# Mixer layer: parts of normalisation and softplus moved from VectorE to ScalarE and GpSimd, time-step products one step later

### What does this kernel compute?

```python
xn = (h - mean(h)) / sqrt(var(h) + 1e-5)          # h: [64, 113, 256]
gate = sigmoid(xn @ W2 + b2)                      # [64, 113, 512]
u = sigmoid(causal_depthwise_conv(xn @ W1 + b1, conv_w, conv_b))
xp = u @ x_proj_w                                 # 64 time-step rows, 16 B, 16 C
delta = softplus(xp[..., :64] @ dt_proj_w + dt_proj_b)
dA = exp(delta[..., None] * A)                    # 16 states, A = -exp(A_log)
dBu = delta[..., None] * B[:, :, None, :] * u[..., None]
state = dA_t * state + dBu_t                      # over 113 positions
y_t = sum_n(state * C_t)
h = h + ((y + u * D_skip) * gate) @ Wo + bo
```

### What was edited?

The normalisation becomes four ScalarE passes, xn = rstd * h + shift, with shift = -mean * rstd; GpSimd makes both numbers, and adds epsilon. ScalarE copies the time-step rows to SBUF, and makes w - 1 in place behind Ln. GpSimd subtracts e from it; VectorE keeps the two last operations of softplus, in slots 27 and 29 instead of 26 and 27. The time-step products and the transposes come one slot later.

```diff
-                 19: "DT0", 20: "DT1", 21: "DT2", 22: "DT3", 23: "XT0", 24: "XT1"}
+                 20: "DT0", 21: "DT1", 22: "DT2", 23: "DT3", 24: "XT0", 25: "XT1"}
 # GpSimd
                 if i == 18:
-                    pool.wait_ge(d_ln, q * 3 + 3)
-                    pool.tensor_tensor(rstd[0:T, :], veps[0:T, :], half[0:T, :], ALU.pow).then_inc(g_rstd, 1)
+                    pool.wait_ge(d_ln, q * 2 + 2)
...
+                    pool.tensor_tensor(shift[0:T, :], mv[0:T, :, 0], half[0:T, 2 * QUAD:3 * QUAD], ALU.mult).then_inc(g_rstd, 1)
+                    pool.tensor_tensor(rstd[0:T, :], mv[0:T, :, 1], half[0:T, QUAD:2 * QUAD], ALU.add).then_inc(g_rstd, 1)
+                    pool.wait_ge(g_rstd, q * 4 + 2)
+                    pool.tensor_tensor(rstd[0:T, :], rstd[0:T, :], half[0:T, 0:QUAD], ALU.pow).then_inc(g_rstd, 1)
+                    pool.wait_ge(g_rstd, q * 4 + 3)
+                    pool.tensor_tensor(shift[0:T, :], shift[0:T, :], rstd[0:T, :], ALU.mult).then_inc(g_rstd, 1)
...
-                if i in (27, 28):
+                if i in (28, 30):
...
                     pool.tensor_tensor(du[b][:, r], delta[b][:, r], u[b][:, r], ALU.mult).then_inc(g_du, 1)
+                if i in (26, 28):
+                    r = (i - 26) // 2
+                    part = slice(2 * r, 2 * r + 2)
+                    pool.wait_ge(a_sp, q * 8 + 4 * r + 4)
+                    pool.tensor_tensor(absz[:, part], upad[:, part, :, TAPS - 1:], absz[:, part], ALU.subtract).then_inc(g_sp, 1)
 # ScalarE
+                if i in (19, 20):
+                    if i == 19:
+                        act.wait_ge(g_rstd, q * 4 + 4)
+                    for s in (2 * (i - 19), 2 * (i - 19) + 1):
+                        ins = act.activation(xn[0:T, s, :], fresh[0:T, s, :], ACT.Identity,
+                                             scale=rstd[0:T, s:s + 1], bias=shift[0:T, s:s + 1])
...
+                if i == 19:
+                    made(w, "XP")
+                    act.activation(dts, pp[0:RANK, 0:C], ACT.Copy).then_inc(a_dts, 1)
...
-                for r in {22: (0,), 23: (0,), 24: (0, 1), 25: (1,)}.get(i, ()):
+                for r in {23: (0,), 24: (0,), 25: (0, 1), 26: (1,)}.get(i, ()):
...
                         act.activation(lnw[:, part], wpart, ACT.Ln).then_inc(a_sp, 1)
+                        act.wait_ge(a_sp, at + 3)
+                        act.activation(wpart, wpart, ACT.Identity, bias=half[:, 2 * QUAD:2 * QUAD + 1]).then_inc(a_sp, 1)
 # VectorE
-                if i == 20:
-                    dve.wait_ge(g_rstd, q + 1)
                     for s in range(QUAD):
-                        ins = dve.tensor_scalar(xn[0:T, s, :], fresh[0:T, s, :], mv[0:T, s, 0:1], rstd[0:T, s:s + 1],
-                                                ALU.subtract, ALU.mult)
...
-                    dve.tensor_copy(dts, pp[0:RANK, 0:C])
...
-                if i in (26, 27):
...
-                    dve.scalar_tensor_tensor(out=absz[:, part], in0=wpart, scalar=-1.0, in1=absz[:, part],
-                                             op0=ALU.add, op1=ALU.subtract).then_inc(d_sp, 1)
+                if i in (27, 29):
+                    r = (i - 27) // 2
...
+                    dve.wait_ge(g_sp, q * 2 + r + 1)
+                    dve.tensor_tensor(lnw[:, part], lnw[:, part], absz[:, part], ALU.subtract).then_inc(d_sp, 1)
```

More of the change, by code:

```diff
@@ L96, in mixer_phase @@
         sel = m.sb("sel", [96, 2 * NS, P], BF16)
-        half = m.sb("half", [P, QUAD])
+        half = m.sb("half", [P, 3 * QUAD])
         patches = m.sb("patches", [P, KTOK, QUAD * ROWS])
@@ L110, in mixer_phase @@
         spare = m.sb("spare", [1, 1])
-        veps = m.sb("veps", [P, QUAD])
         rstd = m.sb("rstd", [P, QUAD])
+        shift = m.sb("shift", [P, QUAD])
         xn = m.sb("xn", [P, QUAD, D])
@@ L144, in mixer_phase @@
         g_rstd = m.sem("g_rstd")
-        d_xn = m.sem("d_xn")
+        a_xn = m.sem("a_xn")
+        a_dts = m.sem("a_dts")
+        g_sp = m.sem("g_sp")
         a_tap = m.sem("a_tap")
@@ L239, in load @@
                     sp.wait_ge(kept, 32 * q)
-                    sp.wait_ge(d_xn, q)
+                    sp.wait_ge(a_xn, q)
                 sp.dma_start(fresh[IMG:T, :, :], quad_of(io["txt"], q)).then_inc(text_in, 16)
@@ L283, in _ @@
         def _(pool):
-            pool.memset(half[:], -0.5).then_inc(consts, 1)
+            pool.memset(half[:, 0:QUAD], -0.5).then_inc(consts, 1)
+            pool.memset(half[:, QUAD:2 * QUAD], EPS).then_inc(consts, 1)
+            pool.memset(half[:, 2 * QUAD:3 * QUAD], -1.0).then_inc(consts, 1)
             pool.memset(sel[:], 0.0).then_inc(consts, 1)
             pool.memset(upad[:, :, :, 0:TAPS - 1], 0.0).then_inc(consts, 1)
-            pool.wait_ge(consts, 3)
+            pool.wait_ge(consts, 5)
             for a in range(3):
@@ L296, in pre_a @@
                 if i == 18:
-                    pool.wait_ge(d_ln, q * 3 + 3)
-                    pool.tensor_tensor(rstd[0:T, :], veps[0:T, :], half[0:T, :], ALU.pow).then_inc(g_rstd, 1)
+                    pool.wait_ge(d_ln, q * 2 + 2)
+                    if not first(q):
+                        pool.wait_ge(a_xn, q)
+                    pool.tensor_tensor(shift[0:T, :], mv[0:T, :, 0], half[0:T, 2 * QUAD:3 * QUAD], ALU.mult).then_inc(g_rstd, 1)
[4 more added lines that the diff above has]
+                    pool.tensor_tensor(shift[0:T, :], shift[0:T, :], rstd[0:T, :], ALU.mult).then_inc(g_rstd, 1)
             def pre_b(i, w, q, b):
@@ L307, in pre_b @@
                         pool.tensor_tensor(u[b][:, j, :, :], u[b][:, j, :, :], tap_out(k, j, b), ALU.add).then_inc(g_conv, 1)
-                if i in (27, 28):
-                    r = slice(2 * (i - 27), 2 * (i - 27) + 2)
-                    pool.wait_ge(d_sp, q * 6 + 3 * (i - 27) + 3)
-                    if i == 27:
+                if i in (28, 30):
+                    r = slice(i - 28, i - 26)
+                    pool.wait_ge(d_sp, q * 4 + (i - 28) + 2)
+                    if i == 28:
                         pool.wait_ge(a_u, q + 1)
                     pool.tensor_tensor(du[b][:, r], delta[b][:, r], u[b][:, r], ALU.mult).then_inc(g_du, 1)
+                if i in (26, 28):
[3 more added lines that the diff above has]
+                    pool.tensor_tensor(absz[:, part], upad[:, part, :, TAPS - 1:], absz[:, part], ALU.subtract).then_inc(g_sp, 1)
             def products(i, q, b):
@@ L361, in _ @@
             act.wait_ge(aconsts, 2)
-            act.wait_ge(consts, 6)
+            act.wait_ge(consts, 8)
             act.wait_ge(dconsts, 2)
@@ L369, in pre_a @@
             def pre_a(i, w, q):
-                if i in (24, 25):
-                    k = i - 24
+                if i in (19, 20):
[4 more added lines that the diff above has]
+                                             scale=rstd[0:T, s:s + 1], bias=shift[0:T, s:s + 1])
+                    if i == 20:
+                        ins.then_inc(a_xn, 1)
+                if i in (25, 26):
+                    k = i - 25
                     made(w, f"XT{k}")
@@ L379, in pre_b @@
                     if j == 0:
-                        act.wait_ge(d_sp, q * 6)
+                        act.wait_ge(d_sp, q * 4)
                     act.activation(upad[:, j, :, TAPS - 1:], pp[:, 0:C].rearrange("p (s t) -> p s t", s=QUAD),
@@ L400, in pre_b @@
                     act.preload_act_table_set("natural_log_exp_and_others")
-                if 20 <= i <= 23:
-                    j = i - 20
+                if i == 19:
+                    made(w, "XP")
+                    act.activation(dts, pp[0:RANK, 0:C], ACT.Copy).then_inc(a_dts, 1)
+                if 21 <= i <= 24:
+                    j = i - 21
                     made(w, f"DT{j}")
@@ L408, in pre_b @@
                         .then_inc(pp_read, 1)
-                for r in {22: (0,), 23: (0,), 24: (0, 1), 25: (1,)}.get(i, ()):
+                for r in {23: (0,), 24: (0,), 25: (0, 1), 26: (1,)}.get(i, ()):
                     part = slice(2 * r, 2 * r + 2)
                     wpart = upad[:, part, :, TAPS - 1:]
-                    at = q * 6 + 3 * r
-                    if (r, i) in ((0, 22), (1, 24)):
+                    at = q * 8 + 4 * r
+                    if (r, i) in ((0, 23), (1, 25)):
                         act.wait_ge(pp_read, use(w, f"DT{2 * r + 1}") + 1)
                         act.activation(absz[:, part], absz[:, part], ACT.Exp, scale=-1.0).then_inc(a_sp, 1)
-                    if (r, i) in ((0, 23), (1, 25)):
+                    if (r, i) in ((0, 24), (1, 26)):
                         act.wait_ge(a_sp, at + 1)
                         act.activation(wpart, absz[:, part], ACT.Identity, bias=1.0).then_inc(a_sp, 1)
-                    if (r, i) in ((0, 24), (1, 25)):
+                    if (r, i) in ((0, 25), (1, 26)):
                         act.wait_ge(a_sp, at + 2)
@@ L449, in decays @@
                 if n == 0:
```

(37 more changed lines are left out.)

### What did one profiled run look like?

The page is one execution under the profiler, slowest core; times in us unless marked ns, Lnnn a source line. Parts: engine busy times, 40 slices in busy tenths (PEclk is TensorE's granted clock), DMA queues, the critical chain, the costliest instruction groups (busy, mean ns, idle before and its releaser), DMA issues. The chain is left out here.

```text
span 4794.5 us, 58689 instructions
## 1 busy us (share of the span) xinstructions
PE 3755.7 (78%) x17802; PEld 2266.7 (47%) x17802; DVE 3095.7 (65%) x4007; ACT 1871.5 (39%) x3595; POOL 2357.9 (49%) x1729
## 2 busy tenths in 40 slices
PE   5788778777788878765887765999999986099891
PEld 2334333333333333334766653666666655066560
DVE  2998898989989899996566654666666645000112
ACT  4556555555555555541233331333333331021120
POOL 4676676667666677663222223444444421650325
PEclk7889898888889888897688886999999995599995
DMA  2000000000000000002111121000000015362655
GB/s 65 13 21 22 21 18 11 21 21 13 21 21 21 21 18 15 8 8 73 35 31 30 30 60 54 15 16 16 17 17 17 17 33 178 120 205 83 184 155 140
DMA packets 164609, 225.82 MB, mean 47 GB/s; under 512 B 15472, under 2 KB 143152, under 8 KB 164112
## 3 DMA queue, kind: packets, MB, share of 16 engines
q1 hardware_dynamic: 146288, 170.01, 11.6%
q0 software_dynamic: 14592, 40.98, 3.3%
q10 hardware_dynamic: 3488, 11.97, 0.6%
HBM read 144.92 MB, written 77.99 MB: 46 GB/s over the span
## 5 line engine op out<-in xcount | busy, mean ns | idle before, releaser
L324 POOL TENSOR_TENSOR m_dbu<-m_du,m_bs 128x904 f32<-128x904 f32 x512 | 1072.3, 2103 | 478.2 <-DVE m_hs L520 478.0
L520 DVE TENSOR_TENSOR_SCAN m_hs<-m_da,m_dbu 128x904 f32<-128x904 f32 x512 | 1042.2, 2036 | 62.5 <-ACT m_da L455 37.8
L639 PE MATMUL m_py<-m_hs,idf 128*128 128x452 f32 x2048 | 1007.5, 620 | 1.2 <-DVE m_hs L529 1.2
L455 ACT ACTIVATE m_da<-m_delta,m_nega 128x448 f32<-128x448 f32 x1024 | 605.8, 628 | 319.0 <-DVE m_hs L520 308.0
L529 DVE TENSOR_TENSOR m_hs<-m_hs,m_pc 128x904 f32<-128x904 f32 x512 | 560.8, 1095 | 54.4 <-PE m_pc L630 39.2
L639 PEld LDWEIGHTS m_py<-m_hs,idf 128*128 128x128 f32 x2048 | 443.7, 217 | 273.4 <-issue 254.6
L630 PE MATMUL m_pc<-m_bc,m_sel 96*128 96x452 bf16 x512 | 203.3, 397 | 372.8 <-DVE m_hs L529 372.6
L1402 POOL TENSOR_TENSOR ga_pr<-ga_pr,ga_rec 113x1808 f32<-113x1808 f32 x64 | 205.5, 3211 | 558.8 <-DVE ga_rec L1477 558.8
L2008 DVE COPY ex_ans<-ex_pd 128x512 f32<-128x512 f32 x32 | 22.1, 691 | 560.1 <-PE ex_pd L2061 560.1
L1473 DVE TENSOR_REDUCE ga_tot<-ga_pr 113x16 f32<-113x1808 f32 x64 | 130.3, 2036 | 295.4 <-ACT ga_pr L1418 295.4
L630 PEld LDWEIGHTS m_pc<-m_bc,m_sel 96*128 96x128 bf16 x512 | 50.4, 98 | 559.1 <-DVE m_hs L529 540.5
(11 more groups left out here) (258 smaller groups left out, 6670.2 us busy)
## 6 DMA issues: line engine op xcount, KB each, us to landing
ex_wi<-in_ewi SPq DMA_DIRECT2D x16, 1024.0 KB, 5.0
ex_wo<-in_ewo SPq DMA_DIRECT2D x16, 1024.0 KB, 8.2
m_patches<-in_patches SPq DMA_DIRECT2D x16, 768.0 KB, 5.9
places<-en_zero ACTq DMA_DIRECT2D x16, 512.0 KB, 3.2
ex_tok<-places SPq DMA_DIRECT2D x16, 512.0 KB, 9.0
answers<-ex_ans SPq DMA_DIRECT2D x16, 512.0 KB, 9.7
ex_x<-normal POOLq DMA_DIRECT2D x16, 452.0 KB, 4.3
h<-m_fresh SPq DMA_DIRECT2D x16, 448.0 KB
```

The costliest lines, as they stand in the source:

```text
L324: pool.tensor_tensor(dbu[i % 4][:], du[b][:, 2 * jp:2 * jp + 2].rearrange("p j s t -> p j (s t)"), bs[:, n, :].unsqueeze(1).to_broadcast([ ...
L455: ins = act.activation(da[i % 2][:, j * C:(j + 1) * C].rearrange("p (s t) -> p s t", s=QUAD)[:, :, 1:T], delta[b][:, 2 * jp + j, :, 1:T], ...
L520: dve.tensor_tensor_scan(cell[:].rearrange("p j c -> p (j c)"), da[i % 2][:, 0:2 * C], dbu[i % 4][:].rearrange("p j c -> p (j c)"), 0.0, A ...
L639: ins = pe.matmul(py[:, j, 0:C], idf[:, :], hs[i % 4][:, j, :], start=(n == 0), stop=(n == NS - 1))
```

### How fast was the old version?

| | |
|---|---|
| Time, median of 3 | 4793.02 us (4791.06 to 4800.13) |
| Profiled execution | 4796.2 us, span 4794.5 us |
| TensorE matmul busy | 3755.7 us (78%) |
| VectorE busy | 3095.7 us (65%) |
| GpSimd busy | 2357.9 us (49%) |
| ScalarE busy | 1871.5 us (39%) |

### What happened to the run time?

The edit saved 1.5% of the run time.

The changed kernel takes 4719.55 us (4716.84 to 4722.29, 4 runs), the kernel before in the same session 4792.04 us: 72.5 us less, a ratio of 0.9846 with a 95% interval of 0.9829 to 0.9863. Nearly all of it lies in the mixer: the first scan starts at 106.1 us instead of 103.1, the last at 2136.5 instead of 2206.5, 70.0 of the 73.9 us by which the profiled execution's span became shorter. One execution of a later experiment, the one with GpSimd's second product of delta and u one slot earlier, took 5012.98 us at a mean granted clock of 0.774, and its four others 4693.24 to 4704.76 us at 0.882 to 0.885; it is left out of the comparisons, and only the lengths of VectorE's and GpSimd's operations are read from its trace.

What follows compares the result with a forecast made beforehand. The prediction took VectorE to bound the mixer: 127 us off it, minus 37 for ScalarE, plus 22 from TensorE's clock, minus 4 for the prologue, gives 108 us less, 4,685 us, range 4,620 to 4,750.

Steps and rivals of the forecast that it cites:

- VectorE bounds the mixer, so work taken off it shortens the time; 127 us leave it: In the mixer, VectorE sets the time while ScalarE and GpSimd mostly wait; 127 us leave it, all on the path.
- The lengths of the moved operations: Per group on VectorE: softplus remainders 4.27, normalisations 2.48, epsilon 1.38, time-step row copy 0.62; 8.75 us in all.
- ScalarE's added passes cost 37 us as waits for decays: In steps 25 and 26, two w-1 passes of about 0.965 us make VectorE wait 2.5 us more per group, 37 us.
- TensorE gives 22 us back through its clock: Behind the softplus, shorter VectorE pauses let TensorE's granted clock fall less often: 1.5 us per group, 22 us.
- The prologue costs 4 us: In the prologue, chains get more hops between engines, costing about 4 us.
- The rival, 11 us of waiting per group for decays and time-step products: Late decays in steps 24 to 27 and time-step products cost VectorE 11 us per group, near 4,815 us; slower 0.07.

### Why was the prediction right in direction and range, and a third of the forecast gain did not come?

Forecast were 4,685 us (4,620 to 4,750), 108 us less; measured were 4719.55, 72.5 us less. The main cause, shown by parts: moving normalisation, epsilon and time-step rows off VectorE gives 71 us by itself, and the later slots give 39 us by themselves (4724.03 and 4756.41 against 4795.21 us); both together, with the softplus remainder left on VectorE, took 4694.17 us, 97 us less than before. The move of the remainder to ScalarE and GpSimd gives 25 us of that back, and 72.5 are left.

- *VectorE bounds the mixer, so work taken off it shortens the time; 127 us leave it.* The direction was right, and so was the size: 126.8 us of operations are gone. That all of it lay on the path was the step that failed: what VectorE's remaining operations would lose was put at nothing. The two softplus operations that stayed on VectorE took 98.2 us instead of 72.2, because in 13 of 15 groups the last one, in the second half of the channels, now meets GpSimd's products. Of its 2.88 us there, 1.78 are waiting. With GpSimd's second product of delta and u drawn one slot forward, so that GpSimd is idle there, the operation took 1.10 us every time, and the kernel 4697.83 us.
- *The lengths of the moved operations.* Some were never work. The addition of epsilon to four numbers, priced at 1.376 us, took 0.17 us in the prologue, where no products of GpSimd run beside it; the remainder, priced at 2.135, took 1.10 there; four normalisations, priced at 2.48, took 1.38 there and 2.25 us beside the scans. By these lengths about 60 of the 126.8 us were waiting for GpSimd, an estimate: 31 in the remainder, 17 in epsilon, 12 in the normalisation. The price was real as long as GpSimd stood in the way, but it could also be had by timing: with the later slots alone the remainder fell from 66.2 to 51.1 us.
- *ScalarE's added passes cost 37 us as waits for decays.* Mechanism half right: ScalarE does become late, but the wait for decays grew only by 10.2 us (37.8 to 48.0). The larger part comes by way of TensorE. ScalarE copies the transposes out of the shared PSUM tile behind its softplus passes, TensorE waits up to 3.96 us for that copy, and the row of C behind it keeps VectorE waiting 2.50 us in a step. With the two copies put first, the wait for the row of C fell from 43.4 to 4.1 us and the kernel took 4670.07 us; with ScalarE's w - 1 pass left out of the whole change (GpSimd then subtracts e from itself) it took 4683.65 us.
- *TensorE gives 22 us back through its clock.* The granted clock rose in the stretch of the scans from 0.89 to 0.92. But VectorE's waits for TensorE's results did not fall in the whole change: 146.1 us before, 152.9 after. By these waits nothing of the 22 us came. The later slots alone bring these waits to 125.1 us, and the whole change with the two copies put first to 88.6: ScalarE's late copies put new pauses in place of the old ones.
- *The prologue costs 4 us.* The first scan began 3.0 us later. With the remainder left on VectorE it began at 98.9 us, 7.2 earlier than in the whole change, so the remainder's way over two more engines is what costs there.
- *The rival, 11 us of waiting per group for decays and time-step products.* The idle time grew by 28.6 us in all, not by 8.5 us more in each of 15 groups.

So 127 - 26 - 28.6 stands where the prediction had 127 - 37 + 22 - 4. Of the 35 us that are missing, 26 are the two longer operations, which had no term in the sum, and the rest is idle time, 28.6 us instead of a net 19.

The parts do not add up in the whole time: 71 and 39 make 110, together they gave 97. In the mixer they do: the last scan began 67.7 us earlier with the moved operations alone, 38.5 earlier with the later slots alone, and 106.8 earlier with both (2138.8, 2168.0 and 2099.7 instead of 2206.5 us). What is missing lies behind the mixer, where the profiled execution with both took 2597 us from the last scan to the end, and the others 2585, 2587 and, before, 2588. Why is open. The copies put first were not tried together with the remainder left on VectorE.

### What carries over to other kernels?

Before an operation is moved off the engine that bounds, its length in a quiet stretch of the same trace is compared with its length in the busy one: what differs is waiting, and may simply pass to the next operation, or go away by shifting a slot. An engine that is busy for 41% of the time, as ScalarE is here, can still be the one that everybody waits for in two of 32 steps; what it does in those steps, and in which order, counts more than its total. Where several producers share one PSUM tile, as here, a late reader holds up TensorE's later instructions, those for other tiles too (3.96 us in one step), so reads of that tile come first in the reader's slot. A change of several parts is timed part by part: here one of three lost 25 us.

### What did the runs show of the hardware that was not expected?

VectorE's element-wise operations on SBUF tensors alone and GpSimd's products ran one after the other, not side by side, and the profile books the waiting as busy time: softplus's last operation took 1.10 us alone and 2.88 us behind a product, while GpSimd's pair of products stretched from 4.18 to 5.09 us. The Trainium skill's page "SBUF — State Buffer", section "Who interferes with whom", states it as a rule: a VectorE instruction with two SBUF inputs contends with a GpSimd instruction that reads SBUF, and in "SBUF: two separate sides" that the one that starts first keeps the port for its whole length. This trace agrees: the delayed operations end 0.96 us after GpSimd's product. The scan and the multiplication by the row of C, with one input in PSUM, show no such wait: they stayed at 2025 to 2042 and 1085 to 1098 ns in all 512 cases, many of them beside the same products. Operations with one input tensor in SBUF waited too: in the kernel before, the addition of epsilon took 0.17 us alone and 1.34 to 1.95 us beside products, and the first normalisation of a group up to 1.28 us instead of 0.40.
